# An attention and mixture-of-experts block on one Trainium2 core: the score operands copied from tile to tile instead of through DRAM

### Which function is being tuned?

```python
h = _layernorm(x) * (1 + ca) + sa
x = x + ga * attn(h)            # q, k, v = h @ W.T + b; softmax(q k / sqrt(8)) v; @ Wo.T + bo
h = _layernorm(x) * (1 + cb) + sb
x = x + gb * ffn(h)             # top 2 of 8 experts, silu(h wg) * (h wu), wd, weighted sum
```

### Which lines change?

Four edits, all in the first stage.

1. The DRAM tensors of the parts are gone. `load_stack` copies each block of 8 rows of a stack straight out of `q_parts` or `k_parts`: 12 transfers of 64 KB for q and 12 for k in each batch, each from 64 partitions to 8.
2. On SP the q stack of batch b + 1 is filled before shift 1 of batch b, and the k stack behind it. Ahead of the q stack, on `prm_a`, stands a new wait for the last exponential product of batch b - 1, which still reads the buffer.
3. GpSimd's next split of q or k waits until the stack's transfers have landed, since they read the parts' tile.
4. The twelve steps on VectorE are gone. GpSimd adds eps, raises to the power -0.5 (`ALU.pow` on 128x4), and subtracts the mean instead of adding its product.

```diff
-STACK_DMAS = 4
+STACK_DMAS = 2 * TERMS
...
             def load_x_a(n, d):
...
                 sp.dma_start(x_a[:, :, :], x[b].rearrange("(t p) d -> p t d", p=P)).then_inc(xa_loaded, 16)
+                if n > 1:
+                    wait(sp, st_ready, lambda n: STEPS * (n - 2), n, d)
                 sp.dma_start(prm_a[:, :], prm_d[b]).then_inc(xa_loaded, 16)
...
-                for first, n_parts, u in PART_RUNS[i]:
-                    sp.dma_start(dram[b][u:u + n_parts].rearrange("u r s -> r u s"), parts[:, first:first + n_parts, :]
-                                 ).then_inc(parts_stored[i], 16)
-            def load_stacks(n, d):
...
-                for i, st, dram in ((0, q_st, q_parts_d), (1, k_st, k_parts_d)):
-                    wait(sp, parts_stored[i], lambda n: 48 * (n + 1), n, d)
-                    for side in range(2):
-                        lo = SIDE * side
-                        sp.dma_start(st[n % 2][lo:lo + STACK, :, :].rearrange("p j s -> p (j s)"),
-                                     dram[b][:, lo:lo + SIDE, :].rearrange("u (e j) s -> u e (j s)", e=DK)
-                                     ).then_inc(stack_ready, 16)
+            def load_stack(i, n, d):
...
+                st, parts = ((q_st, q_parts), (k_st, k_parts))[i]
...
+                for u, part in enumerate(PART_OF[i]):
+                    for lo in (0, SIDE):
+                        sp.dma_start(st[n % 2][lo + DK * u:lo + DK * (u + 1), :, :], parts[lo:lo + SIDE, part, :]
+                                     ).then_inc(stacked[i], 16)
...
                 if b + 2 < NB and b >= 0:
                     load_x_a(b + 2, d)
+                if b + 1 < NB:
+                    load_stack(0, b + 1, d)
                 if 0 <= b < NB:
                     stack_shift(b, 1, d)
                 if b + 1 < NB:
-                    store_parts(1, b + 1, d)
-                    load_stacks(b + 1, d)
+                    load_stack(1, b + 1, d)
...
-                if b + 2 < NB:
-                    store_parts(0, b + 2, d)
...
                             if k == 8 and half == 0:
-                                wait(pe, stack_ready, lambda b: 16 * STACK_DMAS * (b + 2), b, d)
+                                for i in range(2):
+                                    wait(pe, stacked[i], lambda b: 16 * STACK_DMAS * (b + 2), b, d)
...
-                wait(pool, parts_stored[i], lambda n: 48 * n, n, d)
+                wait(pool, stacked[i], lambda n: 16 * STACK_DMAS * n, n, d)
...
-                        if place in NORM_AT:
-                            norm_step(NORM_AT.index(place), n, d)
...
-                wait(pool, ln_step, lambda n: LN_STEPS * (n + 1), n, d)
-                pool.tensor_tensor(to, x1_s[:, :, :], rstd, ALU.mult).then_inc(ln2_step, 1)
...
-                pool.tensor_tensor(to, to, nmr, ALU.add).then_inc(ln2_step, 1)
+                wait(pool, stats_ready, lambda n: n + 1, n, d)
+                pool.tensor_tensor(var, mv_b[:, :, 1], eps[:, :].to_broadcast([P, QT]), ALU.add).then_inc(ln2_step, 1)
+                pool.tensor_tensor(to, x1_s[:, :, :], mean.unsqueeze(2).to_broadcast([P, QT, D]), ALU.subtract).then_inc(ln2_step, 1)
...
+                pool.tensor_tensor(rstd, var, minus_half[:, :].to_broadcast([P, QT]), ALU.pow).then_inc(ln2_step, 1)
...
+                pool.tensor_tensor(to, to, rstd.unsqueeze(2).to_broadcast([P, QT, D]), ALU.mult).then_inc(ln2_step, 1)
```

More of the change, by code:

```diff
@@ L96 @@
 MAP_BURST = 3
-LN_STEPS, ROUTE_STEPS, PLACE_STEPS = 12, 17, 10
+NORM_STEPS, ROUTE_STEPS, PLACE_STEPS = 5, 17, 10
 def lin(f, n, d):
@@ L240, in adaln_block @@
         mv_b = sb("mv_b", [P, QT, 2])
-        ln2 = sb("ln2", [P, 4, QT])
+        ln2 = sb("ln2", [P, 2, QT])
+        eps = sb("eps", [P, 1])
+        minus_half = sb("minus_half", [P, 1])
         row = [sb(f"row{i}", [P, ROW_G]) for i in range(2)]
@@ L320, in adaln_block @@
         one_ready = sem("one_ready")
+        norm_consts = sem("norm_consts")
         ones_stacked = sem("ones_stacked")
@@ L330, in adaln_block @@
         split_ready = sem("split_ready")
-        parts_stored = [sem(f"{kind}_parts_stored") for kind in "qk"]
-        stack_ready = sem("stack_ready")
+        stacked = [sem(f"{kind}_stacked") for kind in "qk"]
         scores_ready = sem("scores_ready")
@@ L350, in adaln_block @@
         blank_stored = sem("blank_stored")
-        ln_step = sem("ln_step")
         ln2_step = sem("ln2_step")
@@ L385, in adaln_block @@
         EARLY = NB // 4
-        PART_RUNS = (((0, 3, 0), (0, 2, 3), (0, 1, 5)), ((0, 3, 0), (1, 2, 3), (2, 1, 5)))
+        PART_OF = ((0, 1, 2, 0, 1, 0), (0, 1, 2, 1, 2, 2))
         SETUP_W, SETUP_GC, SETUP_MOD, SETUP_MOD2, SETUP_FFN = range(5)
@@ L487, in stack_shift @@
                                  rows[g % 2][:, :]).then_inc(shift_stacked, 16)
-            def store_parts(i, n, d):
+            def load_stack(i, n, d):
                 b = batch_of(n, d)
-                parts, dram = ((q_parts, q_parts_d), (k_parts, k_parts_d))[i]
-                wait(sp, split_ready, lambda n: 2 * n + i + 1, n, d)
-                for first, n_parts, u in PART_RUNS[i]:
-                    sp.dma_start(dram[b][u:u + n_parts].rearrange("u r s -> r u s"), parts[:, first:first + n_parts, :]
-                                 ).then_inc(parts_stored[i], 16)
-            def load_stacks(n, d):
-                b = batch_of(n, d)
-                if d is None and n <= 1:
-                    sp.wait_ge(ones_stacked, 64)
-                for i, st, dram in ((0, q_st, q_parts_d), (1, k_st, k_parts_d)):
-                    wait(sp, parts_stored[i], lambda n: 48 * (n + 1), n, d)
-                    for side in range(2):
-                        lo = SIDE * side
-                        sp.dma_start(st[n % 2][lo:lo + STACK, :, :].rearrange("p j s -> p (j s)"),
-                                     dram[b][:, lo:lo + SIDE, :].rearrange("u (e j) s -> u e (j s)", e=DK)
-                                     ).then_inc(stack_ready, 16)
+                st, parts = ((q_st, q_parts), (k_st, k_parts))[i]
+                if i == 0:
+                    if d is None and n <= 1:
+                        sp.wait_ge(ones_stacked, 64)
+                    if d is None and n == NB - 1:
+                        sp.wait_ge(st_ready, STEPS * (NB - 2))
+                wait(sp, split_ready, lambda n: 2 * n + i + 1, n, d)
+                for u, part in enumerate(PART_OF[i]):
+                    for lo in (0, SIDE):
+                        sp.dma_start(st[n % 2][lo + DK * u:lo + DK * (u + 1), :, :], parts[lo:lo + SIDE, part, :]
+                                     ).then_inc(stacked[i], 16)
             def store_x1(n, d):
@@ L1242, in router_step @@
                     ins.then_inc(route_step, 1)
[L1244 to L1263, removed]
             BATCH_TILES = NH * QT
@@ L1269, in _ @@
             AGGR_AT = QT * (STATS_AT + 1)
-            NORM_AT = [AGGR_AT + 2 + i for i in range(LN_STEPS)]
             ROUTER_AT = ([BATCH_TILES + 27 + i for i in range(16)] + [BATCH_TILES + 46, BATCH_TILES + 47]
@@ L1294, in slot @@
                                 wait(dve, x1_stats, lambda b: 4 * b, b, d)
-                                wait(dve, ln_step, lambda b: LN_STEPS * (b - 1), b, d)
+                                wait(dve, h2_ready, lambda b: b - 1, b, d)
                         if looks and t % 2 == 0:
@@ L1456, in _ @@
             pool.memset(blank[:, :], 0.0).then_inc(one_ready, 1)
+            pool.memset(eps[:, :], EPS).then_inc(norm_consts, 1)
+            pool.memset(minus_half[:, :], -0.5).then_inc(norm_consts, 1)
+            pool.wait_ge(norm_consts, 2)
             pool.wait_ge(one_ready, 2)
@@ L1487, in second_norm @@
             def second_norm(n, d):
-                rstd, nmr = (ln2[:, v, :].unsqueeze(2).to_broadcast([P, QT, D]) for v in (1, 2))
+                mean, var, rstd = mv_b[:, :, 0], ln2[:, 0, :], ln2[:, 1, :]
                 scale, shift_by = (row[n % 2][:, c0:c0 + D].unsqueeze(1).to_broadcast([P, QT, D]) for c0 in (ROW_C, ROW_S))
@@ L1493, in second_norm @@
                 wait(pool, scattered, lambda n: 16 * 2 * QT * (n - 1), n, d)
-                wait(pool, ln_step, lambda n: LN_STEPS * (n + 1), n, d)
-                pool.tensor_tensor(to, x1_s[:, :, :], rstd, ALU.mult).then_inc(ln2_step, 1)
-                wait(pool, ln2_step, lambda n: 3 * n + 1, n, d)
-                pool.tensor_tensor(to, to, nmr, ALU.add).then_inc(ln2_step, 1)
-                wait(pool, ln2_step, lambda n: 3 * n + 2, n, d)
+                wait(pool, stats_ready, lambda n: n + 1, n, d)
+                pool.tensor_tensor(var, mv_b[:, :, 1], eps[:, :].to_broadcast([P, QT]), ALU.add).then_inc(ln2_step, 1)
+                pool.tensor_tensor(to, x1_s[:, :, :], mean.unsqueeze(2).to_broadcast([P, QT, D]), ALU.subtract).then_inc(ln2_step, 1)
+                wait(pool, ln2_step, lambda n: NORM_STEPS * n + 1, n, d)
```

(6 more changed lines are left out.)

3 lines of the change are left out of this document (removed).

### What does the profiler show before the change?

How to read it: one execution, slowest core, us unless ns; L and a number is a source line. 1 busy time by engine, 2 the same in 40 slices (tenths; PEclk the granted TensorE clock), 3 DMA queues, 4 the chain that set the end, 5 groups by cost and what they waited for, 6 DMA issues and landing times.

```text
span 1309.5 us, 24716 instructions
## 1 busy us (share of the span) xinstructions
PE 1037.5 (79%) x6746; PEld 463.1 (35%) x6747; DVE 918.8 (70%) x1774; ACT 810.5 (62%) x1356; POOL 650.2 (50%) x965
## 2 busy tenths in 40 slices
PE   3578888888878888888888788888787787989980
PEld 1212222222222222222222223222221677988970
DVE  7577787787778796878878687878782444435645
ACT  2257776676666776777767677766666554554540
POOL 5033150636363553627454453627252577887853
PEclk9669998898898999999999899989889899999995
DMA  8231222315131312223231313223103223355577
GB/s 246 82 108 34 82 74 66 89 55 154 43 110 46 97 54 88 85 69 108 61 103 45 97 45 98 86 67 92 43 22 77 64 62 92 98 144 146 163 200 208
DMA packets 143123, 121.27 MB, mean 93 GB/s; under 512 B 20709, under 2 KB 133458, under 8 KB 139986
## 3 DMA queue, kind: packets, MB, share of 16 engines
q1 hardware_dynamic: 134354, 102.50, 27.9%
q0 software_dynamic: 8704, 17.97, 4.2%
HBM read 66.07 MB, written 53.76 MB: 92 GB/s over the span
## 4 chain that ended last, share of the span: by engine, by line
PE 36%; DMA 16%; issue 13%; ACT 10%; DVE 9%; POOL 9%; SPq 5%; DVEq 0%; POOLq 0%; ACTq 0%
PE ps L835 11%; DMA q_st<-shift_l 8%; ACT probs L1039 6%; DMA k_st<-k_parts_d 6%; PE ps L817 5%; DVE maxes L1302 4%; PE ps L883 4%; PE ps L808 4%; PE ps L900 3%; ACT o_aug L1051 2%; PE ps L758 2%; PE ps L892 2%; POOL ys_d L1622 2%; PE ps L738 1%; POOL xs_d L1554 1%
## 5 line engine op out<-in xcount | busy, mean ns | idle before, releaser
L1302 DVE TENSOR_REDUCE maxes<-ps 128x2 f32<-128x1024 f32 x512 | 616.0, 1221 | 197.3 <-PE ps L808 193.9
L1039 ACT ACTIVATE probs<-ps 128x1024 f32<-128x1024 f32 x512 | 524.6, 1025 | 226.9 <-PE ps L817 223.9
L835 PE MATMUL ps<-probs,v_aug 128*32 128x512 f32 x2048 | 287.2, 634 | 33.1 <-ACT o_aug L1051 29.6
L808 PE MATMUL ps<-k_st,q_st 62*128 62x512 bf16 x1024 | 211.7, 411 | 86.4 <-DVE maxes L1302 46.3
L817 PE MATMUL ps<-q_st,k_st 64*128 64x512 bf16 x1024 | 206.6, 400 | 64.4 <-ACT probs L1039 55.4
L1508 POOL TENSOR_TENSOR shift_h<-shift_n,one 16x128 bf16<-16x128 f32 x64 | 25.2, 394 | 384.3 <-ACT shift_n L1024 384.2
L808 PEld LDWEIGHTS ps<-k_st,q_st 62*128 62x128 bf16 x1024 | 49.6, 94 | 334.6 <-DVE maxes L1302 169.6
L1554 POOL DMA_INDIRECT xs_d<-h,rows_o x128 | 125.2, 978 | 36.2 <-issue 34.7
L1418 DVE COPY probs<-ps 88x256 f32<-88x256 f32 x144 | 60.4, 419 | 115.8 <-PE ps L892 107.0
L817 PEld LDWEIGHTS ps<-q_st,k_st 64*128 64x128 bf16 x1024 | 51.1, 94 | 154.0 <-ACT probs L1039 116.5
L900 PE MATMUL ps<-wd_t,probs 88*128 x576 | 94.8, 288 | 0.1
(11 more groups left out here) (217 smaller groups left out, 1388.9 us busy)
## 6 DMA issues: line engine op xcount, KB each, us to landing
q_st<-q_parts_d SPq DMA_DIRECT2D x32, 384.0 KB
k_st<-k_parts_d SPq DMA_DIRECT2D x32, 384.0 KB
q_parts_d<-q_parts SPq DMA_DIRECT2D x16, 384.0 KB, 2.6
k_parts_d<-k_parts SPq DMA_DIRECT2D x16, 384.0 KB, 2.6
probs<-ys_d SPq DMA_DIRECT2D x24, 256.0 KB, 4.5
q_st<-xs_d SPq DMA_DIRECT2D x72, 65.0 KB
k_st<-xs_d SPq DMA_DIRECT2D x72, 65.0 KB
q_parts_d<-q_parts SPq DMA_DIRECT2D x16, 256.0 KB, 2.8
```

Source lines behind the costliest of these rows:

```text
L808: mm = pe.matmul(ps[:, 2 * half + side, :], q_st[bs % 2][rows, js, P * t:P * (t + 1)], k_st[bs % 2][rows, js, :], start=True, stop=True)
L835: mm = pe.matmul(ps[VW * i:VW * (i + 1), PV_BANK, :], v_aug[bp % 2][:, hh, GROUP * gp + i, :], probs[:, gp % 2, i, S * hh:S * (hh + 1)], s ...
L1039: act.activation(probs[:, g % 2, pair_at:pair_at + 2, S * t:S * (t + 1)], ps[:, 2 * EXP_AREA:2 * EXP_AREA + 2, :], ACT.Exp, scale=SCALE).t ...
L1302: dve.tensor_reduce(maxes[g % 2][:, :, hh // 2, tile:tile + 1], ps[:, 2 * area:2 * area + 2, :], AX.X, ALU.max).then_inc(maxes_done, 1)
```

### What were the times without the change?

| | us |
|---|---|
| median of three runs | 1300.43 |
| lowest and highest | 1297.98, 1311.08 |
| the profiled execution, its own time | 1311.41 |
| its span, first to last instruction | 1309.5 |
| PE busy | 1037.5 |
| VectorE busy | 918.8 |
| ScalarE busy | 810.5 |
| GpSimd busy | 650.2 |

### Did it help?

Change in run time: -4.9%.

| | us |
|---|---|
| kernel before, median of 10 runs on the same chip | 1308.34 (1291.82 to 1314.76) |
| changed kernel, median of 10 runs | 1240.07 (1238.51 to 1243.96) |
| ratio, with its 95% interval | 0.9509 (0.9474 to 0.9544) |
| its profiled execution, own time and span | 1244.03, 1242.2 |
| forecast | 1233 (1208 to 1310) |

The changed kernel is about 5% faster. The ratio leaves out runs more than 1.5% above the fastest of their kernel, among them 1314.76 and the profiled execution of before (1311.41), so it is not the quotient of the two medians.

The account below looks back on a forecast made before the run. Bound: PE waiting for late k stacks at k = 8, with a slow clock after, plus norm steps on VectorE. 14 batches of 5.4 us give -76, the start -2: 1311.4 - 78 = 1233 us, range 1208 to 1310.

Parts of the forecast that it names:

- The stack wait by order: Third gap, k = 8: q stack ahead of shift 1, k stack behind it; wait and slow clock go, 18.39 becomes 13.54 us.
- the ideal gaps: The four gaps between a batch's shifts with nothing late: 12.79, 13.32 and twice 13.54 us, 53.19 in all.
- Norm steps off VectorE: First two gaps of a batch: 27.71 us falls to batch 1's 26.11, 1.6 us saved; bounds 0 and 4.25.
- only the norm counts: Rival: something else is late at k = 8, the third gap stays, 22 us gained, 1289; its range (1255 to 1295) 0.16.
- x, the time of one transfer: One new stack transfer on SP's queue: taken as 0.65 us; shift 1 held up only over 1.07, k stack over 1.06.
- The landing behind the row: Time to land after a row of transfers: estimated 1.5 us, under the 2.6 of `prm_a`.
- The 0.4 us given back for GpSimd's chain: Deduction per batch for the thinner cover of GpSimd's splits and norm ahead of shift 1.
- The first stacks: PE's start before the batches: 51.37 us becomes 49.4 by 32.3 + 24x + 1.5, so -2 us; bounds -6 and +45.
- The power: GpSimd's power in the norm: 0.5 us, covered; PE waits at k = 3 only beyond 1.1 us.
- Only x_a could have wanted the queue: SP's queue before k = 0: waiting there for batch b - 1's last exponential product delays nothing else, `x_a` being already issued.
- Slow transfers: Rival: eight-partition transfers over 1.06 us make PE wait at k = 4 and k = 8; 1351 at 1.3 us; chance 0.16.
- The signs: Right: gaps about 13 us, batches 53 to 54, no later `k_st` wait; wrong: PE waits at k = 4 and 8, or 3.

### Why the prediction came out as it did

*The stack wait by order (4.2 us a batch).* Held. SP's order is the cause: with the DRAM way in the new order the wait for `k_st` is gone too. With it went the low clock at k = 8. In the run with spread rows, where nothing is late, a batch takes 53.01 us, so the 53.19 taken from the ideal gaps was right.

*Norm steps off VectorE (1.6 us a batch).* The size held roughly, the independence didn't. Beside the new order it is worth 1.27 us a batch by the profiles, 17.8 in all, and 25 by medians on two chips (22 forecast); alone it costs 23. The prediction added two terms that aren't additive, and the rival "only the norm counts" (1289) couldn't have happened as priced: with the stacks still late, the norm brings a loss.

*x, the time of one transfer.* Mis-sized: 0.65 was SP's issue time (0.66 measured), but a transfer into eight neighbouring partitions takes 0.74 to 0.96. The prediction had the right question in its rival and took the answer from the wrong rows, those of the issue.

*The landing behind the row (1.5 us).* Also too small. In the batch from 448.48 the row starts at 7.50 and twelve transfers end at 7.50 + 12 x 0.96 = 19.0; the shift behind them is there at 22.07, 3.05 later. PE wanted it at 20.8. So the limit for x at k = 4 is (20.8 - 10.55) / 12 = 0.85, not 1.07, and the changed kernel lies on both sides of it: the batch at 89 GB/s doesn't wait, the one at 68 waits 1.27 us. That is nearly all of the difference between 53.05 and 54.41 us.

*The 0.4 us given back for GpSimd's chain.* The batches came to 53.97, near the forecast 53.6, partly by luck. The 0.4 stood for a chain that cost nothing but in the one batch with the blank stores, and the slow transfers, which the sum held to be covered, took its place: 53.97 against 53.01 us a batch with the rows spread.

*The first stacks (-2 us).* Wrong in sign: +5.6. The formula is right with x = 0.96: 32.3 + 24 x 0.96 + 1.5 = 56.8, and the trace has 56.93. The 51.37 that it is set against is less firm: with the stacks of before the run with the norm alone starts at 54.40, and the two runs with the DRAM way in the new order at 56.13 and 58.18. Of the 11 us between the forecast and the profiled execution 7.6 lie here, 14 x (53.97 - 53.6) = 5.2 in the batches, and 2.2 go the other way.

*The power (0.5 us).* Mis-sized, 1.04, without an effect on the median: it stayed just inside the 1.1 us given as the limit at k = 3, and the run that took it off the chain gained nothing but in one batch of its profile.

*"Only x_a could have wanted the queue".* Missed the sixteen blank stores, which stand ahead of one batch's q row. Here they put shift 1 off by 1.7 us, PE waits 3.0 us for it, and the batch takes 57.40 us, 3.7 more than the other 13; in the run with the DRAM way their batch lost 10.8 us by it and the median 9.

*Slow transfers, the rival on the other side.* Right in mechanism and in place, too cheap by 47 us at x = 1.36. The 2.6 us that it set beside x are not of a transfer alone, as it says: sixteen of those 32 stores of 65 KB go out in one row.

*The signs.* PE never waited for `k_st` after the first stacks, and the batches took 53 to 54 us. The gaps of about 13 us throughout didn't come: in the batch from 448.48 they are 17.30, 10.56, 13.02 and 13.53, since shift 1 still leaves when GpSimd's chain lets it, which the prediction's own working had at 17.2. And PE did wait for the shift at k = 4, a sign named for a wrong forecast, in 8 batches and at an x below the limit given for it.

By the Trainium skill, SBUF — State Buffer, Door 1: The DMA port swizzle, eight neighbouring partitions reach two ports of 27.2 GB/s, an estimated 54 GB/s together. The direction agrees: with four or eight groups of four partitions instead of two the rate rose from 68 to 100 GB/s, all that SP asks for. The 1306 us by that rule, with one transfer after the other, didn't come: the trains went at 68 and 89 GB/s. That doesn't refute the figure for a port. Successive transfers of a train write other groups and may overlap, and no run here times one alone.

### What carries over to other kernels?

A saving in front of a wait is worth nothing until the wait is gone, and can cost: price two edits on one chain together, as what is late after both. For a train of transfers ask two times, the issue and the flow, and take the longer; rows of issues say nothing of the second. And choose the destination's partitions: here eight rows two apart instead of side by side cost nothing and gave 1.5%.

### What was not expected of the hardware?

- A train of 64 KB transfers into eight neighbouring partitions flows at 68 to 89 GB/s; into eight that are 2 or 4 apart at 98 to 100, with a DMA share of 0.36 to 0.38 instead of 0.58. Why it is 68 in one batch and 89 in the next stays open: from the batch at 395.43 us on the waits come in every second batch, as the two buffers of a stack alternate, but whether the buffer is the cause wasn't tried.
- Halves of 32 KB into four neighbouring partitions hold the DMA engines about as long per byte as the spread rows: 49 GB/s at a share of 0.20. So the slow case isn't told by the number of neighbours alone; what in it slows the engines stays open.
- A power on 128x4 numbers takes GpSimd 1.04 us, an addition of that size 0.20.
